# A graph attention layer: a quarter of the adjacency tiles moved out of the node stage and in between the edge tiles

### Which function is being tuned?

```python
h = jnp.maximum(_layernorm(x, axis=-1), 0.0)
# the attention, on h:
h = jnp.einsum('ni,hif->hnf', x, W)
s1 = jnp.einsum('hnf,hf->hn', h, a1)
s2 = jnp.einsum('hnf,hf->hn', h, a2)
scores = jax.nn.leaky_relu(s1[:, :, None] + s2[:, None, :], negative_slope=ALPHA)
scores = jnp.where(adj[None] > 0, scores, NEG_BIG)
att = jax.nn.softmax(scores, axis=-1)
out = jnp.einsum('hnm,hmf->hnf', att, h)
# heads side by side, elu, and then
x = x + elu(out)
```

### Which lines change?

The node stage keeps all 48 tiles of x but takes only 36 adjacency tiles, six beside every eight nodes. The other 12 (the rows of the last 12 tiles) are loaded in the edge stage, two in every six edge tiles for the first 36 of them; ScalarE converts each in four pieces at the ends of two steps, TensorE packs it within the sums of a tile, and VectorE scans, decodes and places the lists at the ends of its steps. The word buffer, a bank of PSUM, is one for the late tiles. To make room, buffers are laid over others, the third gather buffer on that of the weights. Unused slots no longer fetch the row of zeros: their index is out of bounds and is skipped, the gather buffers are zeroed once by GpSimd, and a minimum on VectorE holds the scores of such slots down, one more operation per edge tile.

```diff
+    NODES, ADJ = 8, 6
+    A_ADJ = T // NODES * ADJ
+    LATE = T - A_ADJ
...
-            each_tile(sp, load, 0)
+            each_node(sp, load_x, load_adj, 0, 0)
...
+                if r == 2 and has_late(has):
+                    sp.wait_ge(piece_done, QUARTERS * (PAIR * i + 1))
+                    sp.dma_start(in_quarters(raw[0]), adj_tile(A_ADJ + PAIR * i + 1)).then_inc(late_landed, 16)
+                if r == 4 and has_late(has) and has_late(lambda k: has(k - UNROLL)):
+                    sp.wait_ge(piece_done, QUARTERS * (PAIR * i + 2))
+                    sp.dma_start(in_quarters(raw[0]), adj_tile(A_ADJ + PAIR * i + 2)).then_inc(late_landed, 16)
...
+            nc.gpsimd.memset(gath[0], 0.0).then_inc(gath_zeroed, 1)
...
-                        bounds_check=N, oob_is_err=False).then_inc(gathered[r % 3], 16)
+                        bounds_check=N - 1, oob_is_err=False).then_inc(gathered[r % 3], 16)
...
+            def convert_late(i, u, g):
+                n = PAIR * i + u
+                if g == 0:
+                    act.wait_ge(late_landed, 16 * (n + 1))
+                    act.wait_ge(words_packed, A_ADJ + n)
+                piece = slice(g * QUARTER, (g + 1) * QUARTER)
+                nc.scalar.activation(mask[0][:, piece], raw[0][:, piece], ACT.Relu,
+                                     accum_out=late_sum[:, bass.ds(n, 1), g]).then_inc(piece_done, 1)
...
+                if r < 4 and has_late(has):
+                    for g in (0, 1) if r % 2 == 0 else (2, 3):
+                        convert_late(i, r // 2, g)
...
+            def late_lists(i, r, has):
+                if has_late(has):
+                    if r in (2, 4):
+                        u = r // 2 - 1
+                        scan(A_ADJ + PAIR * i + u, u, late_words_ps)
+                    if r == 5:
+                        decode_words(A_ADJ + PAIR * i)
+                if r < 2 and late_before(has):
+                    t0 = A_ADJ + PAIR * (i - 1)
+                    at = bass.ds(t0, PAIR)
+                    if r == 0:
+                        decode_lists(t0)
+                        dve.wait_ge(listed, A_ADJ // PAIR + i)
+                        nc.vector.tensor_copy(degree_b[:, at], degree[:, at]).then_inc(degrees_late, 1)
+                    else:
+                        dve.wait_ge(prefix_late, i)
+                        late_place(t0, at)
...
-                    settle(2)
+                    dve.wait_ge(step, 2)
+                    nc.vector.tensor_tensor(z[:], zl[:], top_e, ALU.min).then_inc(step, 1)
+                    settle(3)
...
+                late_lists(i, r, has)
...
+                        if c == 3 and r in (2, 4) and has_late(has):
+                            late_words(i, r // 2 - 1, has)
+                        if c == 3 and r == 1 and late_before(has):
+                            late_prefix(i)
```

More of the change, by code:

```diff
@@ L92, in gat_preln_kernel, with of_area @@
         adj_sb = sb("adj_sb", [P, 3, N], I32)
[L93 to L97, removed]
+        AREA = KT * 2 * (HALF + H) + 4 * D + 2 * HF + WORDS
+        area = sb("area", [P, AREA], F32)
+        taken_area = [0]
+        def of_area(n):
+            at = area[:, taken_area[0]:taken_area[0] + n]
+            taken_area[0] += n
+            return at
+        w_sb = of_area(KT * 2 * (HALF + H)).rearrange("p (k s w) -> p k s w", k=KT, s=2)
+        hn = of_area(2 * D).rearrange("p (b d) -> p b d", b=2)
+        hn_t = of_area(2 * D).rearrange("p (b d) -> p b d", b=2)
+        a_sb = of_area(2 * HF).rearrange("p (s w) -> p s w", s=2)
+        low_bits, high_bit = of_area(WORDS)[0:2, :], hn_t[0:2, 0, 0:WORDS]
+        assert (CHUNKS + 1) * ROW <= AREA
+        mask_even = sb("mask_even", [P, N], BF16)
+        ROWS_OF = 3 * 2 * CHUNKS * EXPW
+        edges = sb("edges", [P, ROWS_OF + 2 * EDGES], BF16)
+        assert N <= ROWS_OF + 2 * EDGES
+        mask = [mask_even[:], edges[:, 0:N]]
+        raw = [adj_sb[:, b, :] for b in range(3)]
+        gath = [flat[:, 0:(CHUNKS + 1) * ROW].rearrange("p (c w) -> p c w", c=CHUNKS + 1)
+                for flat in (adj_sb[:, 1, :].bitcast(F32), adj_sb[:, 2, :].bitcast(F32), area[:])]
+        row_of = [edges[:, b * 2 * CHUNKS * EXPW:(b + 1) * 2 * CHUNKS * EXPW].bitcast(F32)
                   .rearrange("p (c w) -> p c w", c=CHUNKS) for b in range(3)]
-        pick = [mask_flat[:, 6 * CHUNKS * EXPW + b * EDGES:6 * CHUNKS * EXPW + (b + 1) * EDGES] for b in range(2)]
+        pick = [edges[:, ROWS_OF + b * EDGES:ROWS_OF + (b + 1) * EDGES] for b in range(2)]
         class dense:
@@ L192, in gat_preln_kernel, with before_edges @@
         out_sb = sb("out_sb", [P, 2, HF], F32)
+        def before_edges(ap, n):
+            return ap.rearrange("p b w -> p (b w)")[:, 0:T * n].rearrange("p (t h) -> p t h", h=n)
+        own_z, own_zl = before_edges(att[:], H), before_edges(exp_att[:], H)
+        resid = before_edges(out_sb[:], 2 * H)
+        own_top = own_z
+        late_resid = sb("late_resid", [P, PAIR, 2 * H], F32)
         pool_const, dve_const = sem("pool_const"), sem("dve_const")
@@ L235, in gat_preln_kernel @@
         LOG_WORDS = WORDS.bit_length() - 1
-        EARLY = T - UNROLL
+        LATE_ROUNDS = LATE // PAIR
+        assert UNROLL * LATE_ROUNDS <= T - UNROLL and LATE_ROUNDS >= 3
         prep_count = {}
@@ L245, in each_tile, with each_node, round_of, known @@
         def each_tile(eng, step, last_lag):
+            peeled = UNROLL * (LATE_ROUNDS - 1)
             for t in range(UNROLL):
                 step(t // UNROLL, t % UNROLL, lambda k: 0 <= t - k < T)
-            with eng.Fori(1, T // UNROLL - 1) as i:
+            with eng.Fori(1, LATE_ROUNDS - 1) as i:
                 for r in range(UNROLL):
                     step(i, r, lambda k: True)
-            for t in range(T - UNROLL, T + last_lag):
+            for t in range(peeled, T + last_lag):
                 step(t // UNROLL, t % UNROLL, lambda k: 0 <= t - k < T)
+        def each_node(eng, node, adjacency, node_lag, adj_lag):
+            def round_of(i, has_node, has_adj):
+                for r in range(NODES):
+                    if node is not None:
+                        node(i, r, has_node(r))
+                    for j in range(r * ADJ // NODES, (r + 1) * ADJ // NODES):
+                        if adjacency is not None:
+                            adjacency(i, j, has_adj(j))
+            def known(i):
+                return (lambda r: lambda k: 0 <= NODES * i + r - k < T,
+                        lambda j: lambda k: 0 <= ADJ * i + j - k < A_ADJ)
+            always = lambda r: lambda k: True
+            last = T // NODES - 1
+            round_of(0, *known(0))
+            with eng.Fori(1, last) as i:
+                round_of(i, always, always)
+            round_of(last, *known(last))
+            for n in range(max(node_lag, adj_lag)):
+                if n < adj_lag and adjacency is not None:
+                    adjacency(last + 1, n, known(last + 1)[1](n))
+                if n < node_lag and node is not None:
+                    node(last + 1, n, known(last + 1)[0](n))
+        def node_landed(i, r, lag):
+            return 16 * (i * (NODES // 4) + (r - lag) // 4 + 1)
+        def adj_came(i, j, lag):
+            return 16 * (i * (ADJ // 3) + (j - lag) // 3 + 1)
+        def has_late(has):
+            return has(-(T - UNROLL * LATE_ROUNDS))
+        def late_before(has):
+            return has(UNROLL) and has(UNROLL - (T - UNROLL * LATE_ROUNDS))
         def landed(i, r, lag, buffers, each=16):
@@ L286, in _, with adj_tile, in_quarters, load_x @@
         def _(sp):
[L287 to L293, removed]
+            def adj_tile(a):
+                return quarter_rows(adj, a)
+            def in_quarters(ap):
+                return ap.rearrange("p (g c) -> p g c", g=QUARTERS)
+            def load_x(i, r, has):
+                t = NODES * i + r
+                if has(-3):
                     if has(1):
                         sp.wait_ge(hn_done, t)
-                    sp.dma_start(x_sb[:, (r + 2) % 3, :], rows(x, t + 2)).then_inc(x_landed[(r + 2) % 3], 16)
-            for t in range(2):
+                    sp.dma_start(x_sb[:, (r + 3) % 4, :], rows(x, t + 3)).then_inc(x_landed[(r + 3) % 4], 16)
+            def load_adj(i, j, has):
+                a = ADJ * i + j
+                if has(1):
+                    sp.wait_ge(mask_done, a)
+                if has(-2):
+                    sp.dma_start(in_quarters(raw[(j + 2) % 3]), adj_tile(a + 2)).then_inc(adj_landed[(j + 2) % 3], 16)
+                elif has(-1):
+                    sp.dma_start(in_quarters(raw[0]), adj_tile(A_ADJ)).then_inc(late_landed, 16)
+            for t in range(3):
                 sp.dma_start(x_sb[:, t, :], rows(x, t)).then_inc(x_landed[t], 16)
@@ L385, in store_row @@
             def store_row(i, r, has):
[L386 to L395, removed]
+                t = NODES * i + r
+                if has(2):
```

(140 more changed lines are left out.)

180 lines of the change are left out of this document (75 added, 105 removed).

### Where does the old version spend its time?

The page is one execution under the profiler, slowest core; times in us unless marked ns, Lnnn a source line. Parts: engine busy times, 40 slices in busy tenths (PEclk is TensorE's granted clock), DMA queues, the critical chain, the costliest instruction groups (busy, mean ns, idle before and its releaser), DMA issues.

```text
span 1273.8 us, 19191 instructions
## 1 busy us (share of the span) xinstructions
PE 897.3 (70%) x5385; PEld 681.3 (53%) x5385; DVE 815.4 (64%) x2154; ACT 772.6 (61%) x1923; POOL 477.8 (38%) x503
## 2 busy tenths in 40 slices
PE   0776767677767636676788778877777777778685
PEld 0544545454445435464666556655556556566464
DVE  5688888888888884455555545565555555555554
ACT  1988888888888824454455455555555545446462
POOL 1000000000000026475555645565556555555650
PEclk9988898888888867799878978898989778887888
DMA  7999999999999736576566756666666666666752
GB/s 280 407 415 416 415 417 417 416 417 417 416 417 416 310 98 190 147 233 203 171 186 189 224 155 194 199 203 199 198 193 207 196 195 200 187 184 189 218 175 90
DMA packets 95973, 331.17 MB, mean 260 GB/s; under 512 B 15809, under 2 KB 15809, under 8 KB 95937
## 3 DMA queue, kind: packets, MB, share of 16 engines
q1 hardware_dynamic: 57504, 202.92, 41.7%
q0 software_dynamic: 38432, 127.83, 32.3%
HBM read 305.33 MB, written 25.36 MB: 260 GB/s over the span
## 4 chain that ended last, share of the span: by engine, by line
DVE 22%; DMA 21%; issue 16%; another core or an unknown queue 15%; PE 13%; ACT 8%; POOL 2%; DVEq 1%; SPq 1%; ACTq 1%; POOLq 0%
DMA adj_sb<-in_adj 18%; PE psum L1031 5%; PE psum L1033 5%; DVE adj_sb L748 4%; ACT adj_sb L472 2%; DVE res L798 2%; POOL adj_sb L404 2%; DMA x_sb<-in_x 2%; ACT mask L416 2%; DVE back L707 1%; PE psum L1004 1%; DVE chosen L705 1%; DVE match L701 1%; DVE out_sb L803 1%
## 5 line engine op out<-in xcount | busy, mean ns | idle before, releaser
L404 POOL DMA_INDIRECT adj_sb<-node_table,index x432 | 445.8, 1032 | 346.6 <-DVE index L711 207.9
L1031 PE MATMUL psum<-adj_sb,mask 128*128 128x256 f32 x864 | 310.2, 442 | 51.0 <-DVE adj_sb L748 39.0
L1033 PE MATMUL psum<-adj_sb,mask 128*128 128x264 f32 x864 | 297.2, 427 | 7.1 <-issue 7.0
L416 ACT COPY mask<-psum 128x507 f32<-128x507 f32 x144 | 81.2, 576 | 345.4 <-remote 227.3
L438 ACT ACTIVATE mask<-adj_sb 128x6144 bf16<-128x6144 int32 x48 | 255.7, 5327 | 54.6 <-DMA adj_sb<-in_adj 54.6
L472 ACT ACTIVATE adj_sb<-adj_sb 128x64 f32<-128x64 f32 x1152 | 285.2, 338 | 0.1
L1031 PEld LDWEIGHTS psum<-adj_sb,mask 128*128 128x128 f32 x864 | 172.8, 215 | 90.9 <-issue 51.8
L954 PE MATMUL psum<-w_sb,hn_t 128*128 128x264 f32 x768 | 218.4, 446 | 0.0
L1033 PEld LDWEIGHTS psum<-adj_sb,mask 128*128 128x128 f32 x864 | 185.2, 215 | 45.8 <-issue 14.8
L748 DVE TENSOR_TENSOR adj_sb<-adj_sb,psum 128x1024 f32<-128x1024 f32 x144 | 192.8, 1395 | 18.0 <-ACT psum L484 17.7
L954 PEld LDWEIGHTS psum<-w_sb,hn_t 128*128 128x128 f32 x768 | 166.2, 223 | 59.1 <-issue 24.7
(11 more groups left out here) (145 smaller groups left out, 1139.9 us busy)
## 6 DMA issues: line engine op xcount, KB each, us to landing
adj_sb<-in_adj SPq DMA_DIRECT2D x48, 3072.0 KB, 18.2
x_sb<-in_x SPq DMA_DIRECT2D x96, 256.0 KB, 10.6
node_table<-row_sb POOLq DMA_DIRECT2D x48, 260.0 KB, 6.1
adj_sb<-node_table SPq DMA_DIRECT2D x48, 256.0 KB
out<-out_sb SPq DMA_DIRECT2D x48, 256.0 KB
adj_sb<-node_table,index POOLq DMA_INDIRECT x432
w_sb<-in_L_gnn_W SPq DMA_DIRECT2D x8, 128.0 KB, 3.2
a_sb<-in_L_gnn_a SPq DMA_DIRECT2D x2, 256.0 KB, 6.5
```

Source lines behind the costliest of these rows:

```text
L404: nc.gpsimd.indirect_dma_start(gath[r % 3][:, c, :], None, table, bass.IndirectOffsetOnAxis(index[:, r % 2, c:c + 1], 0), bounds_check=N, ...
L416: nc.scalar.copy(row_of[r % 3][:, g * GROUP:(g + 1) * GROUP, :], expand_ps[(GROUPS * r + g) % 2]).then_inc(row_of_done, 1)
L1031: nc.tensor.matmul(to[:, 0, 0:HALF], one_hot, gath[b][:, c, 0:HALF], start=(c == 0), stop=(c == OWN))
L1033: last = nc.tensor.matmul(to[:, 1, 0:HALF + H], one_hot, gath[b][:, c, HALF:ROW], start=(c == 0), stop=(c == OWN))
```

### How long did it take before?

| what | value |
|---|---|
| median of 3 runs | 1276.64 us (1271.94 to 1279.69) |
| the profiled execution's own time | 1275.9 us |
| its span in the trace | 1273.8 us |
| TensorE busy | 897.3 us, 70% |
| VectorE busy | 815.4 us, 64% |
| ScalarE busy | 772.6 us, 61% |
| GpSimd busy | 477.8 us, 38% |
| data moved | 331.17 MB, 260 GB/s over the span |
| mean granted TensorE clock | 0.869 of full speed |

### What did the forecast say?

The prediction took the node stage to be bound by its loads and summed 1276.6 us, less 80 there, plus 90 for edge stage and preparation, to about 1287 us, 8 times in 10 between 1215 and 1330.

### Faster or slower?

New time over old: 1.045, so slower.

The changed kernel takes 1332.67 us (median of 10 runs, 1318.69 to 1340.82) against 1272.47 us of the kernel before beside it: 1.045 times as long, 95% interval 1.04 to 1.0501. It is slower, by 60 us.

The account below looks back on a forecast made before the run.

Parts of the forecast that it names:

- the one on the late tiles' loads: Edge stage: the 12 tiles' loads return where DMA engines have room (0.62, 188 GB/s); no waiting was priced for them.
- ScalarE's conversions: Edge stage: conversions in quarters, with TensorE's packing, add perhaps 20 us where nothing hides them.
- The node stage, taken as 80 us less: Node stage, bound by loads: 12 fewer adjacency tiles are worth about 90 us at 417 GB/s, taken as 80.
- the 310 us given for ScalarE: Node stage: ScalarE estimated busy some 310 of the remaining 335 us, close to the loads, so 80 us was taken.
- The preparation, taken as 4 us more: Preparation: costs 4 us more, of which less overlaps.
- VectorE's new work, taken as 7 us a late tile in the loop: Edge stage: scan, decoding and placing mostly lengthen the loop, 7 us a late tile, 84 us for 12.
- 12 us for the minimum: Edge stage, VectorE: the extra minimum adds 48 times about 0.25 us, 12 us.
- 30 us of slack: Edge stage: slack of up to 1.5 us a tile takes back some 30 us of the added work.
- The prediction's rival: Edge stage: waits for TensorE absorb two thirds of VectorE's new work, about 1225 us; faster by over 0.5% had 0.38.

### Why was the prediction wrong?

The prediction took 80 us off the node stage, put 4 on the preparation and 86 on the edge stage, most of it new VectorE work, and came to 10 us slower. Measured were 60 us slower, 1332.67 against 1272.47 us.

The step that failed is the one on the late tiles' loads. Because the DMA engines had room in the edge stage (a mean share of 0.62), a load moved there was taken to cost no waiting, and ScalarE's conversions with TensorE's packing were put at perhaps 20 us. The main cause of the 60 us is a wait for just such a load. Of the two late adjacency tiles of a round of six edge tiles, the second is loaded about 16 us after its buffer is free, because its load stands in its queue behind a transfer that waits for a tile's output (buffer free at 540.2 us, load issued at 555.96; ScalarE comes to the tile at 555.0 and gets it at 571.7). ScalarE works in a fixed order, so the weights of the next edge tile stand behind that conversion, then VectorE's product and TensorE's sums. ScalarE waited 84.7 us for it in five rounds. With the load issued one step sooner and nothing else changed the wait fell to 9.9 us and the kernel from 1332.67 to 1267.78 us, level with the kernel before. The Trainium skill (PSUM — Partial Sum Buffer, "Engine vs sequencer instructions") says that ScalarE's queue is strictly first in, first out; the trace agrees, with the next tile's weights starting right after the late quarters, at 574.65 us.

Where the time went can be added up from the first output to the last. This stretch took 733.7 us in the kernel before and 856.3 in the changed one; 794.8 with the load sooner, 782.1 without the fills besides (that this stretch shortened there has no shown cause), and 724.0 with the edge loop written out as well. These are single traces.

Point by point:

- **The node stage, taken as 80 us less: right in size.** Without GpSimd's fills the first output comes at 457.1 us and not at 534.5, 77.4 us sooner. One figure on the way was off: the 310 us given for ScalarE are 292 by its own rates (48 times 7.4 less 12 times 5.3).
- **The preparation, taken as 4 us more: too small.** GpSimd's fills of the gather buffers were not priced. VectorE's operation beside them took 13.38 us and not 0.19, and without the fills the first output came 13.6 us sooner, so the kernel kept 63.8 us of the gain. The Trainium skill (SBUF — State Buffer, "Who interferes with whom") has GpSimd and some VectorE operations, a tensor_scalar in its two-port modes among them, lock one pair of ports, the later one standing still; this tensor_scalar did stand, over three fills in a row, but its recorded start, 376.54 us, is before that of the first fill, 376.68, so the trace doesn't show that it was the later one.
- **VectorE's new work, taken as 7 us a late tile in the loop, with 12 us for the minimum: right in size, wrong in effect.** From the first output to the last VectorE is busy 496.5 us in the changed kernel and 406.4 in the kernel before, 90 more (forecast: 96). The prediction held that most of this lengthens the loop, and granted 30 us of slack. But with the load sooner, no fills and the loop written out, the stage with 87 us more of VectorE work takes 724.0 us, 9.7 less than before. VectorE's idle time before the pick fell from 246.9 us to 135.9 with the load sooner. The prediction's rival, that waits for TensorE take the work in, was the better reading. It doesn't hold in every place: with each late tile scanned twice (42 us of work) the kernel took only 9.7 us more, but the steps behind one of the two scans of a round grew by the whole scan, and idle time behind the jumps of the loop went away in its place. How much was taken in by idle time, and how much the rest of the change gave back (rows no longer fetched, say), is not separated.
- **ScalarE's conversions: the term that hid the cause.** Only their own 1.47 us a quarter was counted. That they need a load to have landed, in an order in which the next tile's weights follow, was not. A mean DMA share (0.62 before, 0.57 after) says nothing about when one load is issued.
- **Not foreseen either: the jumps back.** With the load sooner and no fills the kernel takes 1250.69 us, and with the edge loop written out besides 1191.03; against the kernel before beside each that is 0.9807 and 0.9472, a gain of some 43 us. Writing out the loop of the kernel before gave 1274.64 against 1276.87 us. So the cost came with the change. VectorE's visible idle time, 28 us in the changed kernel, is only a part of it; steps of 19 us follow each jump. Why is open.

That the kernel came out slower, as forecast, was luck: the forecast's own cost was mostly absent, and a late load, the fills and the jumps stood in its place. The range ended at 1330, just below the 1332.67 measured. With the load sooner and no fills the kernel is 0.9807 of the kernel before (0.9654 to 0.9961), so moving the tiles is a gain by itself, though a smaller one than the 77 us that the node stage gives.

### What carries over to other kernels?

When work with a load of its own is put into another stage, write down for each such load when its buffer is free, what stands before its issue in the queue, and which engine reaches the data first with what behind it: a mean DMA share can't show a load that goes out too late, and one late load stops every engine that follows in a fixed order. An idle engine's fill is not free if another engine stands still beside it, as VectorE did here for 13 us, so look for an operation in the trace that takes many times its usual time. And when idle time of an engine is priced by adding work to it, read in the trace which idle time shrank: the total alone can look cheap because another wait went away.

### What did the runs show of the hardware?

- One VectorE tensor_scalar on 128x48 int32 elements took 13.38 us beside three GpSimd fills of 4.45 us, and 0.19 us without them. It is recorded from 376.54 to 389.92 us, the fills from 376.68 to 389.87: it didn't get in between two of them.
- In the looped form of the changed kernel VectorE stood 5.5 to 6.9 us and then 2.1 to 3.5 us right after each of three jumps back, with no releaser in the trace. With the load sooner and no fills, looped and written out took 0.9807 and 0.9472 of the kernel before (1250.69 and 1191.03 us, on two chips). The granted clock of the step with the first jump was 0.77 looped and 0.79 written out, so the clock of that step doesn't explain its 22.24 against 16.26 us. The kernel before, with five jumps, took 1276.87 us looped and 1274.64 written out.
